# A mixture-of-experts layer with decayed attention: the router in column strips of TensorE, expert weights copied by GpSimd, and loads and statistics in another order

### What does this kernel compute?

```python
xn = _layernorm(x, axis=-1)                     # x is (32, 256, 128)
x = x + _L0_attn_ref(xn, ...) + _L0_ffn_ref(xn, ...)

# attention, 8 heads of 128, on each sequence of 256 rows
q, k, v = x @ Wq.T, x @ Wk.T, x @ Wv.T          # split in heads
G = jnp.cumsum(-softplus(x @ Wg.T + bg), axis=1)
A = (q @ k.T) * scale * exp(G_t - G_s, causal) * lamw(t, s)
out = (A @ v) @ Wo.T + x                        # then layernorm, ln_g, ln_b

# feed-forward, top 1 of 8 experts, 128 -> 512 -> 128
xn = x * rsqrt(mean(x * x) + EPS) * rms_w
logits = einsum('btd,ed->bte', xn, gate_w)
top1 = argmax(softmax(logits))
h = silu(xn @ W1[e] + b1[e]); ye = h @ W2[e] + b2[e]   # e = top1 of the row
out = ye * top1_score
```

### What does the change do?

The logits are now computed transposed. For each chunk of 2048 rows, four matmuls take the router's weights (32 columns of them, 8 in use) as the stationary operand and 512 rows of x each as the moving one, and write to four different strips of 32 partitions. ScalarE copies that bank to SBUF, four transposes on TensorE turn it back, and ScalarE copies the logits out of it; the order of the logits in their tile stays the same. `acc` serves as the bank for both, so each chunk waits for the one before it.

In the expert stage GpSimd copies W1 and W2 of the tile's expert into double buffers (`w1cur`, `w2cur`). Before, VectorE copied W1 and TensorE read W2 at an address from a register. The SiLU signals once for a tile, where it signalled for each of its four parts; the first two tiles are scaled, turned and fetched ahead of the steady loop.

The row statistics of later tiles move from the beginning of VectorE's body to its middle, the loads of x move behind the value rows, the first expert rows are loaded ahead of the value rows of body 16, and in the body after the experts VectorE copies its first part of `u` ahead of the softplus and scan. The diff is cut to its core.

```diff
@@ -65,15 +65,13 @@
 XW = D + 4
 C_RMS = D
 ST = NT + E
-GRP = 4
-NG = NT // GRP
 CONSTS = 17
 FIRST, STEP, EARLY = 16, 4, 4
 STATS = (NT - FIRST) // STEP
 READY = 8
 SENDS, SENT0 = 6, 4
 SEND_END = SENT0 - (-NT // SENDS)
-X_TILES = ((0, EARLY), (EARLY, FIRST), (FIRST, 40), (40, NT))
+X_TILES = ((0, EARLY), (EARLY, FIRST), (FIRST, 28), (28, NT))
 NS = 4
 
 
...
@@ -142,9 +140,10 @@
         wstage = sb("wstage", [P, 4, H * D])
         w1 = wstage[:].rearrange("p a b -> p (a b)").rearrange("p (e f) -> p e f", e=E)
         w2 = sb("w2", [P, E, FT, D])
+        w2cur = sb("w2cur", [P, 2, FT, D])
         m_p = sb("m_p", [P, 2, H, D], F32R)
         n_p = sb("n_p", [P, 2, H * D], F32R)
...
+        gate = sb("gate", [P, 32])
         rmsw = sb("rmsw", [P, 1])
...
@@ -222,6 +222,13 @@
         acc = psum("acc", [P, 4, D])
         arg_bank = [arg[:, k].rearrange("p h t -> p (h t)") for k in range(2)]
         ybank = [acc[:, 2, :], misc[:, 2, 0:D]]
+
+        def later(stage):
+
+            def run(k, q):
+                if not (isinstance(k, int) and k < 2):
+                    stage(k, q)
+            return run
 
         def staggered(stages, eng):
...
             columns(1)
             sp.dma_start(flat(level), a["c_level"].bitcast(F16)).then_inc(level_in, 16)
             sp.dma_start(val[GR:KR].rearrange("p h t -> p (h t)"), a["c_causal"].bitcast(F16)).then_inc(level_in, 16)
-            tiles(1)
 
...
@@ -492,6 +501,7 @@
             sp.wait_ge(const_set, CONSTS)
             value_rows(0)
             sp.wait_ge(mn_full, 4)
+            tiles(1)
             columns(2)
             columns(3)
             tiles(2)
...
@@ -501,13 +511,12 @@
                 sp.dma_start(flat(dst), a[name].bitcast(BF16)).then_inc(w_in, 16)
             load_base(0, 0, False)
             load_base(1, 1, False)
-            tiles(3)
 
             def body(b, i, k, stored_half, loaded_half, weights=False):
 
-                value_rows(b + 1)
                 if isinstance(b, int) and b == HALF - 1:
                     first_rows()
+                value_rows(b + 1)
                 if weights:
                     expert_weights(b - 4)
                 elif isinstance(b, int) and b < SENT0:
@@ -516,6 +525,7 @@
                 load_base(b + 1, 1 - k, loaded_half)
 
             value_rows(1)
+            tiles(3)
             sp.wait_ge(zero_set, 1)
             zero_rows(0)
             body(1, 0, 1, False, False)
@@ -523,7 +533,7 @@
             body(3, 1, 1, False, False)
             for dst, name in ((b1t, "b1t"), (b2row, "b2row")):
                 sp.dma_start(flat(dst), a[name]).then_inc(late_in, 16)
-            sp.wait_ge(logit_full, NG)
+            sp.wait_ge(logitT_full, 4)
             with sp.Fori(2, 6) as i:
                 body(2 * i, i, 0, False, False, weights=True)
...
-            def router(groups):
+            def router(c):
 
                 pe.wait_ge(gate_ready, 1)
-                for j in groups:
-                    c, at = divmod(j * GRP * P, 2048)
-                    if at == 0:
-                        pe.wait_ge(xT_in[c], 16)
-                    for n in range(GRP):
-                        to = (j * GRP + n) * E
-                        wide = min(P, NT * E - to)
-                        mm = nc.tensor.matmul(acc[:].rearrange("p a d -> p (a d)")[:, to:to + wide],
-                                              turned_x[c][:, at + n * P:at + n * P + P], gate[:, 0:wide],
-                                              start=True, stop=True, skip_group_check=True)
-                    mm.then_inc(logit_full, 1)
+                pe.wait_ge(xT_in[c], 16)
+                if c > 0:
+                    pe.wait_ge(logit_out, c)
+                for j in range(4):
+                    mm = nc.tensor.matmul(acc[32 * j:32 * j + 32].rearrange("p a d -> p (a d)"), gate[:],
+                                          turned_x[c][:, 512 * j:512 * j + 512], start=True, stop=True)
+                mm.then_inc(logitT_full, 1)
+
+            def turn_logits(c):
+                pe.wait_ge(logitT_done, c + 1)
+                for n in range(4):
+                    mm = nc.tensor.transpose(acc[:, n, :], logitT[:, n * P:(n + 1) * P], ident[:])
+                mm.then_inc(logit_full, 1)
 
             def ranks():
 
...
                     if n == 0 and first:
-                        pe.wait_ge(logit_out, 1)
+                        pe.wait_ge(logit_out, 4)
...
@@ -724,17 +736,21 @@
                 if one:
                     r_gt(b, c)
                 if first:
-                    router(range(8, 12))
+                    router(2)
                 arguments(b, k, 1, first)
                 r_u(b, k, (2, 3))
+                if first:
+                    turn_logits(2)
                 scores(b, k, 1, first, (0,))
                 scores(b, k, 1, first, (1,))
                 arguments(b, k, 2, first)
                 if first:
-                    router(range(12, NG))
+                    router(3)
                 else:
                     weigh(b, 0, first, first_heads)
                 scores(b, k, 2, first)
+                if first:
+                    turn_logits(3)
                 if two:
                     r_turn(b, "T", b + 2)
                 if first:
@@ -752,9 +768,6 @@
                 weigh(b, 1, first, last_heads)
 
             def experts():
-                def expert_of(k):
-                    return nc.tensor.value_load(texpi[0:1, bass.ds(k, 1)], min_val=0, max_val=E - 1)
-
                 def turn_rows(k, q):
                     pe.wait_ge(xf_done, k + 1)
                     nc.tensor.transpose(sc[:, q % 2, 0, :], xf[:, q % 2, :], ident[:]).then_inc(xT_full, 1)
@@ -763,48 +776,46 @@
                     pe.wait_ge(xT_done, k + 1)
                     pe.wait_ge(w1_done, k + 1)
                     if not (isinstance(k, int) and k < 2):
-                        pe.wait_ge(h_done, FT * k - FT)
+                        pe.wait_ge(h_done, k - 1)
                     for t in range(FT):
                         mm = nc.tensor.matmul(arg_bank[q % 2][:, t * P:(t + 1) * P], w1cur[:, q % 2, t * P:(t + 1) * P], xfT[:, q % 2, :],
                                               start=True, stop=True)
                     mm.then_inc(h_full, 1)
 
                 def project(k, q):
-                    e = expert_of(k)
                     if not (isinstance(k, int) and k < 2):
                         pe.wait_ge(yx_done, k - 1)
+                    pe.wait_ge(w2_done, k + 1)
+                    pe.wait_ge(h_done, k + 1)
                     for t in range(FT):
-                        pe.wait_ge(h_done, FT * k + (t + 1))
-                        mm = nc.tensor.matmul(ybank[q % 2], hT[:, q % 2, t * P:(t + 1) * P],
-                                              w2[:, bass.ds(e, 1), t, :].rearrange("p a d -> p (a d)"), start=(t == 0), stop=(t == FT - 1))
+                        mm = nc.tensor.matmul(ybank[q % 2], hT[:, q % 2, t * P:(t + 1) * P], w2cur[:, q % 2, t, :],
+                                              start=(t == 0), stop=(t == FT - 1))
                     mm.then_inc(yx_full, 1)
 
-                weigh(HALF - 1, 2, False)
-                pe.wait_ge(w2_in, 16 * E)
-                pe.wait_ge(tiles_known, 1)
-
+                weigh(HALF - 1, 2, False, range(H // 2))
+                for k in range(2):
+                    turn_rows(k, k)
+                weigh(HALF - 1, 2, False, range(H // 2, H))
                 pe.wait_ge(misc_used, nth_left(HALF - 1, "Z3") + 1)
-                pe.wait_ge(mult_done, 6 * HALF)
-                staggered(((2, turn_rows), (1, hidden), (0, project)), pe)
+                staggered(((2, later(turn_rows)), (1, hidden), (0, project)), pe)
                 pe.wait_ge(xT_done, ST)
-                pe.wait_ge(h_done, FT * ST)
+                pe.wait_ge(h_done, ST)
 
             pe.wait_ge(gate_in, 48)
             gate_mean()
-            router(range(0, 2))
+            router(0)
             r_turn(None, "T0", 0)
-            router(range(2, 3))
             r_logits(None, "DL0", 0, "T0")
-            router(range(3, 4))
+            turn_logits(0)
             mn_products()
+            router(1)
             pe.wait_ge(mn_used, 1)
             r_z(None, 0, (0, 1))
             r_turn(None, "T1", 1)
-            router(range(4, 6))
             pe.wait_ge(mn_used, 2)
...
                 if not isinstance(b, int) or b <= STATS + 1:
                     normal_rows(READY + STEP * b, STEP)
 
+            def logitsT_out(c):
+                act.wait_ge(logitT_full, c + 1)
+                if c > 0:
+                    act.wait_ge(logit_full, c)
+                nc.scalar.copy(logitT[:], acc[:].rearrange("p a d -> p (a d)")).then_inc(logitT_done, 1)
+
+            def logits_out(c):
+                act.wait_ge(logit_full, c + 1)
+                to = logit[:].rearrange("p (c j n e) -> p c n j e", c=4, j=4, n=4)[:, c]
```

(71 more changed lines are left out.)

### What does the profiler show before the change?

One profiled execution on the slowest core, in us unless ns is written; L12 is line 12 of the kernel. 1 busy time (PEld: TensorE's weight loads), 2 busy tenths in 40 slices (PEclk: granted clock), 3 DMA queues, 4 the chain that ended last, 5 costly groups with the idle time before them and its releaser, 6 DMA issues.

```text
span 790.5 us, 24497 instructions
## 1 busy us (share of the span) xinstructions
PE 754.8 (95%) x7019; PEld 686.6 (87%) x7021; DVE 579.9 (73%) x1387; ACT 546.1 (69%) x1636; POOL 394.1 (50%) x621
## 2 busy tenths in 40 slices
PE   5889999899999999999999999899999999999996
PEld 4888888888888899889999999799999999999995
DVE  5669998888888778865555555577778887778866
ACT  4478778788888887745555555777767777777754
POOL 1223447777777777200000000366677777777775
PEclk9999999999999999999999999999999999999998
DMA  8774445333333333232222221133333233333332
GB/s 277 234 197 115 120 120 162 108 114 107 107 107 110 112 89 88 73 99 61 62 62 61 61 61 52 33 87 93 110 95 99 87 90 91 94 106 88 108 104 64
DMA packets 103722, 81.12 MB, mean 103 GB/s; under 512 B 9480, under 2 KB 93437, under 8 KB 103171
## 3 DMA queue, kind: packets, MB, share of 16 engines
q1 hardware_dynamic: 99587, 72.11, 32.0%
q0 software_dynamic: 4096, 8.53, 3.5%
HBM read 45.74 MB, written 34.86 MB: 102 GB/s over the span
## 4 chain that ended last, share of the span: by engine, by line
PE 69%; DVE 13%; DMA 7%; issue 5%; ACT 3%; SPq 1%; DVEq 1%; ACTq 0%
PE acc L704 14%; PE arg L768 9%; PE misc L572 6%; PE misc L573 6%; PE misc L574 6%; PE arg L676 5%; PE sc L572 5%; PE acc L778 4%; PE sc L573 4%; PE sc L574 4%; PE misc L778 4%; DMA gates_by_part<-pg 3%; DMA val<-gates_by_part 2%; DVE att L1138 2%; PE acc L604 1%
## 5 line engine op out<-in xcount | busy, mean ns | idle before, releaser
L915 ACT ACTIVATE expo<-arg,negG 128x128 f32<-128x128 f32 x768 | 209.1, 386 | 60.7 <-PE arg L676 59.7
L704 PE MATMUL acc<-u,att 128*128 128x128 f32 x1536 | 189.3, 276 | 0.0
L704 PEld LDWEIGHTS acc<-u,att 128*128 128x128 f32 x1536 | 179.3, 192 | 0.2
L981 ACT ACTIVATE att<-arg,b1t 128x128 f32<-128x128 f32 x288 | 82.3, 369 | 76.1 <-PE arg L768 76.0
L1138 DVE TENSOR_TENSOR att<-sc,expo 128x512 f32<-128x512 f32 x192 | 123.3, 683 | 13.3 <-ACT expo L915 10.5
L836 ACT CAST z_p<-misc 128x512 fp32r<-128x512 f32 x128 | 75.2, 588 | 51.7 <-PE misc L574 44.8
L1409 POOL COPY xnb<-xn_all 128x256 f32 (+1 forms) x32 | 15.1, 470 | 190.3 <-PE misc L574 169.5
L1091 DVE TENSOR_TENSOR z_p<-misc,z_p 128x512 fp32r<-128x512 f32 x128 | 84.9, 685 | 18.5 <-ACT z_p L836 18.5
L676 PEld LDWEIGHTS arg<-val,level 117*128 117x128 f16 x2144 | 65.2, 96 | 19.8 <-issue 16.0
L572 PE MATMUL sc<-z_p,xT_p 128*128 128x512 f32 x192 | 81.6, 425 | 0.4 <-DVE att L1138 0.3
L768 PE MATMUL arg<-att,w1cur 128*128 128x128 f32 x576 | 80.0, 282 | 1.3 <-DVE att L1334 1.1
(11 more groups left out here) (165 smaller groups left out, 1604.9 us busy)
## 6 DMA issues: line engine op xcount, KB each, us to landing
values_by_level<-p SPq DMA_DIRECT2D x32, 435.4 KB
val<-values_by_level SPq DMA_DIRECT2D x32, 435.4 KB
rows_by_slot<-rowst SPq DMA_DIRECT2D x4, 1188.0 KB, 7.4
xs<-rows_by_slot SPq DMA_DIRECT2D x72, 66.0 KB, 1.8
y_by_slot<-got SPq DMA_DIRECT2D x72, 64.0 KB, 1.5
out<-base SPq DMA_DIRECT2D x32, 128.0 KB, 1.8
w<-in_xT SPq DMA_DIRECT2D x2, 1024.0 KB, 8.6
wstage<-in_w SPq DMA_DIRECT2D x1, 2048.0 KB, 10.1
```

Source lines behind the costliest of these rows:

```text
L704: mm = nc.tensor.matmul(acc[:, qt, :], att[:, n, h, :], u[:, ks, h * D:(h + 1) * D], start=(h == 0 and n < 2), stop=(h == H - 1 and n != 1))
L915: ins = nc.scalar.activation(expo[:, m, h, :].rearrange("p (a c) -> p a c", a=2), arg[:, :, h, :], ACT.Exp, bias=negG[:, k, ks, h:h + 1])
L981: nc.scalar.activation(hT[:, q % 2, t * P:(t + 1) * P], arg_bank[q % 2][:, t * P:(t + 1) * P], ACT.Silu, bias=b1t[:, bass.ds(e, 1), t]).th ...
```

### How fast was the old version?

| | before |
|---|---|
| median of 3 runs | 793.16 us (790.84 to 798.54) |
| the profiled execution's own time | 792.36 us |
| its span | 790.5 us |
| TensorE matmul, busy | 754.8 us (95%) |
| VectorE, busy | 579.9 us (73%) |
| ScalarE, busy | 546.1 us (69%) |
| GpSimd, busy | 394.1 us (50%) |
| chain of waits: share of TensorE | 69% |
| chain of waits: VectorE, DMA, issue, ScalarE | 13%, 7%, 5%, 3% |
| granted TensorE clock, mean | 0.995 |

### Did it help?

The edit saved 2.5% of the run time.

The kernel after took 774.6 us (median of 10, 772.73 to 776.77) against 793.99 us before, run beside it (median of 10): the ratio is 0.9752, 95% interval 0.973 to 0.9773, or 19.7 us less. The profiled executions took 775.97 us (span 774.2) and 792.36 us (span 790.5), 16.4 us apart. The experiments ran beside the kernel before on other occasions (798.89 and 801.05 us there), so kernels are compared by their ratio to it; 0.001 is 0.8 us. The kernel after itself did not run on those occasions.

What follows compares the result with a forecast made beforehand. TensorE was taken to bound the kernel (95% busy, 69% of the chain of waits). Savings of 5 + 4 + 3 + 1 = 13 us turn 793 into 780 us, range 768 to 798.

Steps and rivals of the forecast that it cites:

- the router: Router matmuls: four strips side by side, plus transposes, remove some 7.6 us of TensorE time, 5 of it on the path.
- the expert stage: Expert tiles: static W2 addresses and fewer waits take about 0.05 us from each of 72 tiles, 4 us.
- its start: Start of the expert tiles: loading first expert rows earlier and preparing two tiles ahead saves about 3 us.
- the seam: Passage after the experts, back to the sequences: gives perhaps 1 us.
- That GpSimd would keep up: Expert tiles: GpSimd's two copies and two idle instructions take 1.9 us a tile, under the 2.17 us period.
- The route to 808 us: Expert tiles: GpSimd register loads and signals make 2.5 us a tile, costing 24 us; slower by over 1%: 0.16.

### Why was the prediction right in its result and wrong in its largest step?

The forecast was 780 us, 768 to 798, with 13 us saved as 5 for the router, 4 for the expert stage, 3 for its start and 1 for the seam (the passage from the last expert tile to the sequences behind it). Measured were 774.6 us and 19.7 us. Stretches are from one profiled execution of each kernel, 16.3 us apart.

- **The main cause of the gain is that the fetch of W1, with its register load, left VectorE's queue in the expert stage.** Put back there alone, it made the kernel slower by 0.0159 of the time before, 12.7 of the 19.7 us, and the 72 expert tiles took 149.3 us in place of 139.1 (152.0 before). With the copy on VectorE but without its register load the tiles took 134.2 us; with copy and load moved behind the scaling of the turned rows, 149.2 us. In the chain of waits of the kernel with the fetch put back, VectorE's instruction queue, with two register loads of about 0.49 us for each tile, set the pace of the loop, 2.13 us a tile, while VectorE was busy for 24 of 40 us; in the kernel before it was 21.7. That the load alone, without the copy, would do the same was not run.
- **The expert stage was priced at 4 us and gave 12.9; that step failed in size and in cause.** It said that fixed addresses for W2 and fewer waits would take 0.05 us off each tile, and held that TensorE was nearly full. With W2 read by register again and GpSimd rid of that copy, the tiles were 2.1 us faster, not slower. Fewer signals were right, and worth 4.7 us of tile time. (The parts do not add up: 10.2 for the fetch of W1 and 4.7 for the signals are more than 12.9, and no run puts W2 by register and the four signals back together.) But a tile can pass TensorE in 1.89 us, not the 2.12 that the step left: before, its matmuls looked busy and were stretched (eight records in 0.90 to 1.15 us, against 0.89 throughout once VectorE kept its copy and lost the register load). Moving W1 off VectorE had been given no value.
- **That GpSimd would keep up was right, though not free.** The step put two copies at 0.67 us and two idle instructions at 0.27 us. Over 100 us of the expert stage after, GpSimd's groups read (line, count | busy us, mean ns | idle before):

```profile
L1511 POOL COPY w2cur<-w 128x512 f32 x51 | 30.6, 600 | 0.0
L1507 POOL COPY w1cur<-wstage 128x512 f32 x51 | 30.6, 599 | 0.0
L1444 POOL TENSOR_TENSOR idle<-idle 1x1 f32<-1x1 f32 x102 | 18.6, 183 | 25.9 <-PE misc L791 13.9 <-PE arg L781 5.6 <-PE acc L791 4.3
```

  That is 1.57 us a tile in place of 1.9, and GpSimd waits for TensorE for about 0.5 us in each (25.9 us over 51 tiles). The route to 808 us, GpSimd at 2.5 us a tile, did not come about. The two copies still cost something: with W2 read by register and GpSimd copying W1 alone the tiles took 137.0 us in place of 139.1, and with GpSimd copying W2 alone and VectorE copying W1 without a register load 134.2.
- **The router was priced at 5 us on the path; its TensorE time fell as forecast, and the gain shrank in waits.** Four strips ran side by side (four matmuls in 1.06 us); the 16 strip matmuls took 5.1 us and the 16 transposes 2.2 to 2.9, near the 3.8 and 3.8 forecast. But TensorE then stood 3.79 us before the third chunk of x, whose load now stands behind other loads of x and landed at 35.16 us in place of 33.52, and the first product of attention and values started at 46.87 us against 46.57 before. With the router of before put back into the new kernel the total was 3.2 us higher, with overlapping intervals, and that product started at 50.12 us, 3.6 us later than before with the same router. So the new order of the loads is the likely taker of the rest; no run undoes it alone. The Trainium skill, page "TensorE: Matmul & The Clock Gate", section "Part 3: Packing small matmuls — row/col tiling", says that matmuls in different column groups of the array run concurrently; the 1.06 us agree.
- **The start of the expert stage was priced at 3 us.** From VectorE's copy of the gates' sum in the last sequence ahead of it to the first matmul with W1 it took 14.0 us in place of 16.0 (14.0 to 14.9 in all eight profiled kernels with the new start): right, and 1 to 2 us in size.
- **The seam, from the experts back to the sequences, was to give 1 us, and no gain is seen.** From the last tile store to the second such gates copy behind it there were 27.05 us in place of 25.0, but the seven experiments, all with the new seam, lie between 24.5 and 27.1, so even the sign is open. No run isolates it.
- **The row statistics that moved from the start of VectorE's body to its middle were missing from the sum.** Put back alone, they cost 4.2 us by the ratios, with intervals that overlap; the time of a sequence in the traces allows 1 to 4 us.

So that the total came out inside the range was in part luck: an unseen 9 us in the tiles, and perhaps some of the row statistics, outweighed what the router and the seam failed to give.

### What carries over to other kernels?

A busy share near 100% on TensorE does not prove that it sets the pace: compare the duration of a run of matmuls with its shortest instance in the same trace (here 0.89 against 0.90 to 1.15 us for eight records), and the loop's period with the sum of those. Where a loop picks its operands by an index in memory, count the register loads in each engine's queue as time of that engine; they are not in its busy time. Here the copy of W1 on VectorE cost no tile time without its register load, and copy and load together cost 15.1 us. And before a faster first step is credited, look at which load the second one waits for.

### What did the runs show of the hardware that was not expected?

- A register load for an index cost VectorE's queue 0.30 us for the load and 0.19 us for the register instructions behind it. A load on TensorE's queue, for W2, left the tiles at 137.0 us, 2.8 us over the fastest that any run showed (134.2), or 0.04 us a tile. The Trainium skill, page "DMA: Bandwidth & Descriptors", section "Latency and other measured facts", gives a floor of about 600 ns for a tensor_load; here the load itself stood at 0.30 us, and the measurement decides.
- VectorE's scaling of the rows, 128 x 128 float32 from SBUF to SBUF, took nearly twice as long while GpSimd copied. Its group over the same 100 us, before and then after:

```profile
L1324 DVE TENSOR_SCALAR xf<-xs 128x128 f32<-128x128 f32 x46 | 12.9, 280 | 0.0
```

```profile
L1358 DVE TENSOR_SCALAR xf<-xs 128x128 f32<-128x128 f32 x51 | 26.3, 516 | 0.0
```

  VectorE's other two operations, which read PSUM, kept their length (339 and 292 ns), and with GpSimd copying W1 alone, at other moments than the scaling, this kept its 280 ns. In the kernel after each of these 51 scalings begins during a copy of GpSimd and ends 82 to 86 ns behind it, however long the two overlap. The Trainium skill, page "SBUF — State Buffer", section "Who interferes with whom", says that a tensor_scalar in a two-port mode and a GpSimd instruction lock each other out of a shared pair of ports; the trace agrees. It cost no time here: the same 518 ns stood in the run with the fastest tiles.
- The granted clock fell after TensorE's wait in the prologue. In windows of 5 us of the kernel after (busy us of the engines, then clock, DMA share, GB/s):

```profile
30.00:35.00 5.00, 1.46 (x8) 0.99 (x6) 4.02 (x20) 2.08 (x7) 2.69 (x6) 1.00 0.95 376
35.00:40.00 5.00, 4.75 (x38) 3.28 (x39) 1.66 (x3) 3.28 (x11) 0.68 (x5) 0.66 0.82 224
```

  TensorE had been idle for most of the first window, and in the second it was granted 0.66 of full speed on the mean, which is a mix of its levels of 2.4 and 1.2 GHz; before the change both windows stood at 1.00. With the router of before put back into the new kernel the second window stood at 0.66 too, so the strips are not the reason; what these two kernels share is the later load of the third chunk of x, for which TensorE waited.
